# Sums of softplus and of the residual move to PE, gathered rows are added at other places

### What is the reference?

```python
delta = softplus(einsum("er,brl->bel", dt_proj_w, dt_lo) + dt_proj_b[None, :, None])
A = -exp(A_log)
def step(state, xs):
    d_t, B_t, C_t, u_t = xs
    state = state * exp(d_t[..., None] * A) + (d_t * u_t)[..., None] * B_t[:, None, :]
    return state, einsum("ben,bn->be", state, C_t)
y = (scan(step) + D * u) * silu(z)                    # 512 channels, 16 states each
x = x + swapaxes(y, 1, 2)
...
out = zeros_like(x).at[tok].add(y * w[:, None])       # 8 experts' rows for each token
x = x + out
...
scores = einsum("bqhd,bkhd->bhqk", rmsnorm(q), rmsnorm(k)) / sqrt(D)
x = x + einsum("bhqk,bkhd->bqhd", softmax(scores), v).reshape(B, Sq, H * D) @ Wo
```

### Which lines change?

In the state-space stage PE sums the four parts of softplus in a bank, with products by the identity and its negative (`sum_up`); ScalarE copies the sum to delta (`keep_delta`), and VectorE makes du from the bank (`make_du`). PE also adds X to the turned result (`turn`), and ScalarE copies the sum back (`keep_sum`). The second half of the first batch's softplus is made between the first steps, the weights of the projection and the convolution have semaphores of their own, and the gating at a batch's end comes one step later. In attention ScalarE norms the tokens' rows (`token_norm`), and the additions of the gathered rows stand behind both pairs of maxima and behind the second low part of the probabilities. Left out of the diff below: declarations, the `wait_ge` on another semaphore for the same thing, and lines that are only indented anew.

```diff
-            sp.dma_start(w_in[:, :, :], d["in_proj"].rearrange("(c p) e -> p c e", p=P)).then_inc(small_loaded, 16)
+            sp.dma_start(w_in[:, :, :], d["in_proj"].rearrange("(c p) e -> p c e", p=P)).then_inc(w_in_loaded, 16)
             load_ctx(0)
+            sp.dma_start(conv_w[:, :, :], d["conv_w"].rearrange("(c p) k -> p c k", p=P)).then_inc(conv_loaded, 16)
             sp.dma_start(w_x[:, :, :], d["x_proj"].rearrange("(c p) e -> p c e", p=P)).then_inc(small_loaded, 16)
             sp.dma_start(w_dt[:, :], d["dt_proj"]).then_inc(small_loaded, 16)
-            sp.dma_start(conv_w[:, :, :], d["conv_w"].rearrange("(c p) k -> p c k", p=P)).then_inc(small_loaded, 16)
             with nc.allow_non_contiguous_dma(reason="one value a partition"):
...
             def turn(n, out):
+                b, ec = n // EC, n % EC
+                pe.wait_ge(x_loaded, 16)
+                pe.matmul(out[:, :].rearrange("p (j l) -> p j l", j=ST), c.ident[:, :],
+                          c.X[:, b * ST:(b + 1) * ST, ec * P:(ec + 1) * P], start=True, stop=False)
                 pe.wait_ge(y_gated, n + 1)
                 for j in range(ST):
-                    tr = pe.transpose(out[:, j * P:(j + 1) * P], gated[:, n % 2, j * P:(j + 1) * P], c.ident[:, :])
+                    tr = pe.matmul(out[:, j * P:(j + 1) * P], gated[:, n % 2, j * P:(j + 1) * P], c.ident[:, :],
+                                   start=False, stop=j == ST - 1)
                 tr.then_inc(y_turned, 1)
+
+            def sum_up(b, ec, out):
+                n = b * EC + ec
+                pe.wait_ge(log_made, n + 1)
+                pe.wait_ge(den_made, n + 1)
+                pe.wait_ge(pos_made, n + 1)
+                pe.matmul(out[:, :], c.ident[:, :], log_part(ec), start=True, stop=False)
+                pe.matmul(out[:, :], c.ident[:, :], mag[:, ec, :], start=False, stop=False)
+                pe.matmul(out[:, :], minus[:, :], den[:, ec, :], start=False, stop=False)
+                pe.matmul(out[:, :], c.ident[:, :], pos[:, ec, :], start=False, stop=True).then_inc(sum_made, 1)
+
+            def emptied(n):
+                if n < EC:
+                    pe.wait_ge(pos_made, n + 1)
+                else:
+                    pe.wait_ge(delta_made, n + 1)
+                    pe.wait_ge(du_made, n + 1)
 
             def also(b, s):
...
                     project_dt(nb, 3, bank[1])
-
-            pe.wait_ge(small_loaded, 128)
+                if s == 26:
+                    pe.wait_ge(neg_made, 1)
+                    pe.wait_ge(pos_made, nn + 3)
+                    sum_up(nb, 0, bank[0])
+                if s == 27:
+                    pe.wait_ge(pos_made, nn + 4)
+                    sum_up(nb, 1, bank[1])
+                if s == 29:
+                    emptied(nn)
+                    sum_up(nb, 2, bank[0])
+                if s == 30:
+                    emptied(nn + 1)
+                    sum_up(nb, 3, bank[1])
+
+            pe.wait_ge(w_in_loaded, 16)
             for ec in range(EC):
                 project(0, ec, first_bank[ec])
             pe.wait_ge(diag_made, 1)
             for ec in range(EC):
                 pe.wait_ge(x_copied, ec + 1)
                 convolve(ec, first_bank[ec])
+            pe.wait_ge(small_loaded, 96)
             project_u(0, bank[0])
             for ec in range(EC):
                 project_dt(0, ec, first_bank[ec])
@@ -400,7 +441,7 @@
                 e, r = s % 2, s % PAIR
                 if r == e:
                     if n < 2:
-                        pe.wait_ge(pos_made, EC)
+                        emptied(EC - 1)
...
@@ -453,6 +493,17 @@
                     act.wait_ge(exp_made, b * EC + ec + 1)
                     act.wait_ge(conv_done, b * EC + ec + 1)
                     act.activation(log_part(ec), mag[:, ec, :], ACT.Ln, bias=1.0).then_inc(log_made, 1)
+
+            def keep_delta(b, ec, out):
+                act.wait_ge(sum_made, (b - 1) * EC + ec + 1)
+                act.activation(slot(delta, b * EC + ec), out[:, :], ACT.Copy).then_inc(delta_made, 1)
+
+            def keep_sum(n, out):
+                b, ec = n // EC, n % EC
+                act.wait_ge(y_turned, n + 1)
+                act.wait_ge(gate_made, b * EC + EC)
+                act.activation(c.X[:, b * ST:(b + 1) * ST, ec * P:(ec + 1) * P],
+                               out[:, :].rearrange("p (j l) -> p j l", j=ST), ACT.Copy).then_inc(x_added, 1)
 
             def gates(b, ecs):
...
@@ -474,9 +525,22 @@
 
             def also(b, s):
                 nb = b + 1
+                n = b * EC
+                if b and s == 1:
+                    keep_delta(b, 2, bank[0])
+                if b and s == 2:
+                    keep_delta(b, 3, bank[1])
+                if b and s == 4:
+                    keep_sum(n - 2, bank[1])
+                if b and s == 6:
+                    keep_sum(n - 1, bank[1])
+                if s == 20:
+                    keep_sum(n, bank[1])
+                if s == 22:
+                    keep_sum(n + 1, bank[1])
                 if s == 3:
                     gates(b, (0, 1))
-                if s == 6:
+                if s == 10:
                     gates(b, (2, 3))
                 if nb == BATCH:
                     return
...
+            act.wait_ge(small_loaded, 96)
             act.activation(a_neg[:, :], a_log[:, :], ACT.Exp).then_inc(a_exp, 1)
             act.wait_ge(ready, 1)
             for ec in range(EC):
                 keep_u(0, ec, first_bank[ec])
             for ec in range(EC):
                 parts(0, ec, first_bank[ec])
-            exponents(0, range(EC))
-            logarithms(0, range(EC))
+            exponents(0, (0, 1))
+            logarithms(0, (0, 1))
             for q in range(BATCH * STEPS):
                 decays(q)
+                if q == 1:
+                    exponents(0, (2, 3))
+                    logarithms(0, (2, 3))
                 also(q // STEPS, q % STEPS)
+            last = BATCH * EC
+            keep_sum(last - 2, bank[1])
+            keep_sum(last - 1, bank[0])
 
         @block.gpsimd
         def _(pool):
...
@@ -529,20 +602,16 @@
 
             def after_sums(b, s):
                 n = (b + 1) * EC
+                if b == 0 and s < 4:
+                    waits((both_made, rest_made, delta_made, du_made)[s], 4)
                 if b > 0 and s == 0:
-                    waits(delta_made, b * EC + 4)
-                if b > 0 and s == 1:
                     waits(du_made, b * EC + 4)
                 if b < 0 or b + 1 == BATCH:
                     return
                 if s in (26, 30):
-                    waits(both_made, n + (s - 26) // 2 + 2)
-                if s in (27, 31):
-                    waits(rest_made, n + (s - 27) // 2 + 2)
-                if s == 28:
-                    waits(delta_made, n + 2)
-                if s == 29:
-                    waits(du_made, n + 2)
+                    waits(den_made, n + (s - 26) // 2 + 2)
+                if s in (28, 29, 31):
+                    waits(du_made, n + (28, 29, 31).index(s) + 1)
 
             def input_product(q):
                 b, s, n = block_of(q)
...
+
+            def make_du(b, ec, out):
+                n = b * EC + ec
+                dve.wait_ge(sum_made, n - EC + 1)
+                dve.wait_ge(delta_made, n + 1)
+                dve.wait_ge(u_made, n + 1)
+                wait(dve, input_made, (b - 1) * STEPS)
+                dve.tensor_tensor(out=slot(du, n), in0=out[:, :], in1=slot(u, n), op=ALU.mult).then_inc(du_made, 1)
 
             def dens(b, ecs):
                 for ec in ecs:
...
@@ -634,50 +706,38 @@
                 dve.tensor_tensor(out=gated[:, n % 2, :], in0=ps_y[n % 2][:, :], in1=gate[:, n % EC, :], op=ALU.mult)\
                     .then_inc(y_gated, 1)
 
-            def add(n, out):
-                b, ec = n // EC, n % EC
-                dve.wait_ge(y_turned, n + 1)
-                dve.wait_ge(gate_made, b * EC + EC)
-                x = c.X[:, b * ST:(b + 1) * ST, ec * P:(ec + 1) * P]
-                dve.tensor_tensor(out=x, in0=out[:, :].rearrange("p (j l) -> p j l", j=ST), in1=x, op=ALU.add)\
-                    .then_inc(x_added, 1)
-
             def also(b, s):
                 n, nb = b * EC, b + 1
+                if b == 0 and s == 0:
+                    dens(0, (2, 3))
+                    boths((2, 3))
+                if b == 0 and s == 1:
+                    rests((2, 3))
+                if b == 0 and s == 2:
+                    deltas((2, 3))
+                if b == 0 and s == 3:
+                    dus((2, 3))
                 if b and s == 0:
+                    apply_gate(n - 2)
+                    make_du(b, 3, bank[1])
+                if b and s == 1:
                     apply_gate(n - 1)
-                    deltas(b, (2, 3))
-                if b and s == 1:
-                    add(n - 2, bank[1])
-                    dus(b, (2, 3))
```

(119 more changed lines are left out.)

### What did one profiled run look like?

One profiled execution on the slowest core, in us unless ns is written; L12 is line 12 of the kernel. 1 busy time (PEld: TensorE's weight loads), 2 busy tenths in 40 slices (PEclk: granted clock), 3 DMA queues, 4 the chain that ended last, 5 costly groups with the idle time before them and its releaser, 6 DMA issues. The chain is left out here.

```text
span 3004.3 us, 42000 instructions
## 1 busy us (share of the span) xinstructions
PE 2476.1 (82%) x11156; PEld 1752.0 (58%) x11174; DVE 1905.5 (63%) x3146; ACT 1259.6 (42%) x2474; POOL 1534.1 (51%) x1262
## 2 busy tenths in 40 slices
PE   5868776497318699999999955889989989999797
PEld 2323322186217577777777744778767767887543
DVE  6999999856106444664444445665676676566496
ACT  3565554243106532322222213555545545555376
POOL 2556555423660166677666635654664655444222
PEclk7989898879658899999999976999999999999899
DMA  5979788625542499998777754444443543333101
GB/s 170 299 251 296 254 280 266 231 99 224 199 192 112 182 332 311 339 321 270 257 259 254 229 169 143 147 130 141 139 142 106 164 135 122 103 112 123 57 1 57
DMA packets 271497, 572.07 MB, mean 190 GB/s; under 512 B 26992, under 2 KB 92656, under 8 KB 270592
## 3 DMA queue, kind: packets, MB, share of 16 engines
q1 hardware_dynamic: 218080, 381.54, 38.1%
q0 software_dynamic: 44032, 167.80, 16.7%
q10 hardware_dynamic: 9248, 21.11, 2.1%
HBM read 361.69 MB, written 208.67 MB: 190 GB/s over the span
## 5 line engine op out<-in xcount | busy, mean ns | idle before, releaser
L555 POOL TENSOR_TENSOR b_u<-du,bc 128x1024 f32<-128x1024 f32 x128 | 300.9, 2351 | 235.6 <-DVE c_state L626 121.6
L409 PE MATMUL ps_y<-c_state,ident 128*128 128x512 f32 x512 | 274.9, 665 | 154.1 <-DVE c_state L626 154.0
L1942 ACT ACTIVATE prob<-ps_s,neg,q_rs 128x512 f32<-128x512 f32 x256 | 197.1, 774 | 330.6 <-DVE neg L2122 318.9
L2026 POOL TENSOR_SCALAR prob<-prob,rden 128x512 f32<-128x512 f32 x256 | 175.2, 694 | 253.4 <-DVE rden L2130 253.4
L617 DVE TENSOR_TENSOR_SCAN state<-ps_decay,b_u 128x1024 f32<-128x1024 f32 x128 | 292.5, 2286 | 11.0
L1459 PE MATMUL ps_o<-w_dn,hid_t 96*128 x632 | 297.9, 593 | 0.0
L409 PEld LDWEIGHTS ps_y<-c_state,ident 128*128 128x128 f32 x512 | 94.6, 202 | 316.6 <-DVE c_state L626 237.0
L1495 ACT ACTIVATE silu_g<-ps_gu 128x192 f32<-128x192 f32 x159 | 52.6, 331 | 530.1 <-PE ps_gu L1440 530.1
L471 ACT ACTIVATE ps_decay<-delta,a_neg 128x511 f32<-128x511 f32 x256 | 166.0, 681 | 224.5 <-DVE state L617 224.0
L1440 PE MATMUL ps_gu<-w_gu_high,rows_t_high 128*128 (+1 forms) x636 | 228.4, 359 | 9.3 <-POOL w_gu_low L1325 7.3
L1325 POOL TENSOR_TENSOR w_gu_low<-raw_gu,w_gu_high 128x1536 fp32r<-128x1536 f32 x64 | 224.2, 3502 | 11.7 <-POOL w_gu_high L1323 11.7
(11 more groups left out here) (336 smaller groups left out, 6006.0 us busy)
## 6 DMA issues: line engine op xcount, KB each, us to landing
bc<-bc_dram SPq DMA_DIRECT2D x128, 512.0 KB, 6.0
raw_gu<-in_gate_up POOLq DMA_DIRECT2D x64, 768.0 KB, 5.7
rows<-rows_dram SPq DMA_DIRECT2D x160, 256.0 KB, 4.6
y_dram<-y SPq DMA_DIRECT2D x158, 256.0 KB, 4.4
rows_dram<-zeros SPq DMA_DIRECT2D x46, 768.0 KB
w_q<-wq_dram SPq DMA_DIRECT2D x64, 512.0 KB, 3.6
w_o<-wo_dram SPq DMA_DIRECT2D x16, 2048.0 KB
w_dn<-in_down POOLq DMA_DIRECT2D x64, 384.0 KB, 6.3
```

The costliest lines, as they stand in the source:

```text
L409: mm = pe.matmul(ps_y[e][:, :], c.ident[:, :], c_state[:, q % 2, g, :], start=False, stop=False)
L555: pool.tensor_tensor(out=b_u[:, q % 2, :, :], in0=slot(du, n).rearrange("p (a l) -> p a l", a=1).broadcast_to([P, G, SEQ]), in1=bc[:, g % ...
L1942: act.activation(prob[:, qt, :], ps_s[qt % 2][:, :], ACT.Exp, scale=q_rs[:, k % 2, qt:qt + 1], bias=neg[:, qt:qt + 1], accum_out=den[:, qt ...
L2026: pool.tensor_scalar(out=prob[:, qt, :], in0=prob[:, qt, :], scalar1=rden[:, qt:qt + 1], scalar2=1.0, op0=ALU.mult, op1=ALU.mult).then_inc ...
```

### What were the times without the change?

| | |
|---|---|
| time, median of 3 runs | 3001.45 us (2993.46 to 3005.33) |
| the profiled execution | 3005.93 us, span 3004.3 us |
| PE busy | 2476.1 us (82%) |
| VectorE (DVE) busy | 1905.5 us (63%) |
| ScalarE (ACT) busy | 1259.6 us (42%) |
| GpSimd (POOL) busy | 1534.1 us (51%) |
| granted TensorE clock, mean | 0.925 |

### Faster or slower?

Faster: a run takes 2.5% less time than it did.

The changed kernel takes 2926.56 us (2923.71 to 2929.45, 4 runs) against 3003.39 us (2993.46 to 3008.31, 4 runs) for the one before: a ratio of 0.9746, 95% interval 0.9731 to 0.9762, so it is 2.5% faster. The profiled execution has a span of 2923.8 us, against 3004.3 us.

The account below looks back on a forecast made before the run. The prediction took VectorE, with its 128 scans, to set the pace in the state-space stage. It summed 31 + 8 + 19 = 58 us, so 3001 - 58 = 2943 us, range 2908 to 2972.

Parts of the forecast that it names:

- The attention term: Attention: gathered-row additions moved behind maxima should return most of PE's 0.63 us idle time per unit, 32 x 0.6 = 19 us.
- normed rows on ScalarE "change little": Attention: having ScalarE instead of VectorE norm the tokens' rows was expected to change little; no size given.
- The state-space term: State-space stage: 36 softplus and 16 residual additions taken from VectorE, at 0.60 us each, save about 31 us.
- the sums would be ready in time: State-space stage: ScalarE, about a step ahead of the scans, was expected to have its copies ready when VectorE asks.
- The start: Kernel's start: moving the second half behind the first scan and giving convolution weights their own semaphore gains 8 us.
- The stall of 5.05 us: Start: VectorE's two den operations of the second half took 5.05 us during GpSimd's first products; moved, this should go.
- The way to a slower kernel: State-space stage: late ScalarE copies and GpSimd's products pushed into scans cost 77 us, giving 3020 us; slower, chance 0.03.

### Why was the prediction right, and two of its terms were not?

The main cause of the gain is where VectorE adds the gathered experts' rows in attention. With only these additions put back to their old places, and all else as changed, the kernel took 2973.0 us instead of 2926.6 us: 46 of the 77 us are lost, and the three batches with gathered rows go back from 697.8 us in sum to 748.3 us (750.4 us before the change). The old places stood in the chain that PE waits for: scores, maxima, exponentials, the next scores; and turned probabilities, their low part, the next turn. Two of the new ones lie behind the maxima, where VectorE waits for exponentials anyway, and the third behind the second low part.

- The time was forecast at 2943 us (2908 to 2972), and 2926.6 us was measured. The direction and the range held, but the sum, 31 us for the state-space steps, 8 for the start and 19 for attention, holds two terms of the wrong size, which partly cancelled. That the number came so near is in part luck.
- *The attention term, 19 us for 32 units of 0.6 us, was too small: attention gained 52.7 us* (from the first to the last exponential, 969.2 to 916.5 us; with only the attention part of the change, 916.7 us). It was priced from one wait, PE's 0.63 us for a low part of the probabilities. That wait was priced rightly: in the three batches with gathered rows it was 18.7 us in sum, and 1.4 us after. But PE's wait there for exponentials also fell, from 19.4 to 11.4 us, that without a recorded cause ahead of the value products from 17.0 to 9.8 us, and that put down to the high part of q from 6.2 to 2.5 us. The four make 36 us. The other 16 us are busy time of PE for the same number of products, 688.7 us before and 672.9 us after; the granted clock of the three batches was 0.95, 0.99 and 0.99 before, and 0.97, 1.00 and 1.00 after. One fall shows in the trace of before: behind a wait of 2.19 us for an exponential the clock was 0.50 for 2 us, the lower of its two levels. An addition ahead of maxima delays the exponentials, and these the bank for the next scores; the forecast priced only the addition between the low parts.
- *That the normed rows on ScalarE "change little" was wrong beside the new places.* With the norm back on VectorE alone the kernel took 2942.6 us, 16 us more. With the old places the same move brought only 2 us (750.4 to 748.3 us for the three batches). The traces show what differs: with the old places the norm's bias, an instruction of one column, takes 2.05 us or more in six or seven cases of 12 and ends as a subtraction of GpSimd (the low part of k, for a later unit) does, whichever engine makes the row. With the new places the bias mostly comes ahead of that instruction and takes 0.15 us, but a row made by VectorE then takes 2.35 us or more in seven cases of 12 instead of 0.55 us, and ends 0.3 us behind the same instruction.
- *The state-space term, 31 us for 52 additions taken from VectorE, was too large: from the first to the last product with C only 9.4 us came off in the trace of after,* and 12.6 and 13.7 us in two other traces with the same state-space stage. About 5.4 us of the difference are no loss, but the second half of the first batch's softplus, which moved into this stretch from the start: four steps of 4.8 to 5.4 us instead of 3.6. Another 1.2 us are two of the additions that lay behind the last product. The step that failed is that the sums would be ready in time, and that nothing else would end the wait: VectorE stood 7.8 us ahead of du, 6.3 of it for PE's sum of four products (the additions before had waited 1.4 us there), its scans waited 1.2 us more, and its products with C took 6.4 us more (174.3 to 180.7 us). 31 - 5.4 - 1.2 - 6.4 - 1.2 - 6.4 = 10.4 us, 1 us from the measured gain. The products' 6.4 us are the uncertain term: in the two other traces they took 176.9 us, 2.6 us more than before. The long ones stand beside products of GpSimd that had waited for the loads of B and C. With the zeros of the row buffers written after these loads and not between them, GpSimd waited for no load (46.7 us with them between), VectorE's products took 166.3 us, and the stretch 488.7 us instead of 500.5.
- *The start, 8 us, was of the right size:* the first product with C came 11.2 us earlier, 5.4 of which were moved behind it, so about 6 us are gained. The stall of 5.05 us that was to go, VectorE's den of the second half beside GpSimd's first products, did not simply go; the scans wait 2.32 us for GpSimd's products instead. PE's first projection also begins earlier (at 7.58 instead of 9.69 us), and the first scan has only two groups' softplus ahead of it; what each is worth was not tried.
- The way to a slower kernel, that VectorE waits at every batch's end and each of the 128 steps takes 0.6 us more, came to pass only in small: du's waits are 7.8 us at three batches' ends.

The state-space part together is worth 20 us: with only the attention part of the change the kernel took 2946.7 us.

### What carries over to other kernels?

Work that nobody waits for (here, additions for a later batch) belongs directly behind the instruction that releases the next engine, not ahead of it, even if its engine is far from full: VectorE was busy 63% of the span. When such work sits in a chain between two engines, count all waits of the engine at the chain's end, in all its places, and not the one that names the instruction. And when the busiest engine of a stage is relieved, look at the second limit first: here the transfer engines were busy 0.83 of the time from 50 to 560 us before the change, and GpSimd had already waited 21.0 us for loads of B and C.

### What was not expected of the hardware?

A VectorE instruction of one column (the bias, 128x1) took up to 2072 ns where it ended with GpSimd's subtraction of two 128x512 tiles, and 150 to 190 ns elsewhere; its mean over 12 was 1388 ns before and 549 ns after, without a change to the instruction. VectorE's product of 128x1024 elements took 1.19 us at least and up to 2.37 us in the trace of after, and wherever it took above 1.3 us it ended 1.08 or 1.09 us behind a product of GpSimd. Such a delay shows as a longer instruction and not as idle time, so a list of waits doesn't have it. And the stretch between the state-space stage and attention, whose instructions but for the first few are the same in every kernel here, took 1248.2 to 1265.1 us in five traces, so that differences of 10 us there say nothing on a change.
